# A third PSUM bank for one piece of the FFN's weights, and first rows turned tile by tile

### What does this kernel compute?

```python
x = x + attn_a(layernorm(x))   # 1: attention over 512 tokens, one head of 128
x = x + ffn(layernorm(x))      # 2: 16 experts, the best 4 of each token
x = x + attn_b(layernorm(x))   # 3: a Mamba2 layer
x = x + ffn(layernorm(x))      # 4: the same experts again

# attn_a
q, k, v = split(x @ w_qkv.T)
out = softmax(q @ k.T / sqrt(8)) @ v
out = out @ w_proj.T + b_proj

# ffn, for each expert
h = t @ w1.T + b1
y = swiglu(h) @ w2.T + b2
acc = acc + route[..., None] * y
```

### Which lines change?

Piece 4 is turned in bank 6 in place of bank 7, on all three engines. Its transposes wait for the first batch's v to be evicted from bank 6, the second batch's projection of v waits for piece 4's low half, and piece 5 waits for the low half of piece 2, the last in bank 7 ahead of it (three pieces done, where it waited for five). Separately, the first batch's four transposes of normalised rows each wait for their own tile, where they waited for all four.

```diff
@@ -256,6 +256,7 @@
 
         PREP3 = 5
         PREP = ((0, 2), (2, 5), (7, 5))
+        PIECE_BANK = {1: 5, 3: 5, 4: 6}
         B1 = NH + NJ + 2
         PH = len(PE_TILES)
 
@@ -672,7 +673,7 @@
                 if not isinstance(b, int) or b >= len(PREP) or k >= PREP[b][1]:
                     return
                 n = PREP[b][0] + k
-                at = bank(5 if n in (1, 3) else 7)
+                at = bank(PIECE_BANK.get(n, 7))
                 quad = n % 4
                 experts = slice(4 * quad, 4 * quad + 4)
                 if n < NE // 2:
@@ -681,7 +682,7 @@
                     eng.activation(w1_hi[:, experts, :], at.rearrange("d (e i) -> d e i", e=4),
                                    ACT.Copy).then_inc(prep2_hi, 1)
                 elif n < NE // 2:
-                    eng.activation(w2_hi[:, experts, :], bank(7).rearrange("i (e h) -> i e h", e=4),
+                    eng.activation(w2_hi[:, experts, :], at.rearrange("i (e h) -> i e h", e=4),
                                    ACT.Copy, scale=(LIMIT + 1.0) / ALPHA).then_inc(prep2_hi, 1)
                 elif n < NE // 2 + PH:
                     j = n - NE // 2
@@ -1157,7 +1158,7 @@
                     eng.tensor_tensor(w1_lo[:, experts, :], at.rearrange("d (e i) -> d e i", e=4),
                                       w1_hi[:, experts, :].bitcast(F32), ALU.subtract).then_inc(prep2_sb, 1)
                 elif n < NE // 2:
-                    eng.scalar_tensor_tensor(out=w2_lo[:, experts, :], in0=bank(7).rearrange("i (e h) -> i e h", e=4),
+                    eng.scalar_tensor_tensor(out=w2_lo[:, experts, :], in0=at.rearrange("i (e h) -> i e h", e=4),
                                              scalar=(LIMIT + 1.0) / ALPHA, in1=w2_hi[:, experts, :].bitcast(F32),
                                              op0=ALU.mult, op1=ALU.subtract).then_inc(prep2_sb, 1)
                 elif n < NE // 2 + PH:
@@ -1563,9 +1564,12 @@
                            stop=True).then_inc(S1["scores"], 1)
 
             def xn_turn(b):
-                wait(eng, S1["xn"], NT * b + NT)
+                if b:
+                    wait(eng, S1["xn"], NT * b + NT)
                 wait(eng, S1["q"], b)
                 for r in range(NT):
+                    if b == 0:
+                        eng.wait_ge(S1["xn"], r + 1)
                     mm = eng.transpose(bank(4)[:, r:SEQ:NT], xn[:, r, :], ident[:, :])
                 mm.then_inc(S1["xnT_ps"], 1)
 
@@ -1577,6 +1581,8 @@
                 wait(eng, S1["xnT"], b + 1)
                 wait(eng, S1["x1"], b - 1)
                 wait(eng, S1["v"], b)
+                if b == 1:
+                    eng.wait_ge(prep2_sb, 5)
                 for t in range(NT):
                     mm = eng.matmul(bank(6)[:, t * D:(t + 1) * D], xnT[:, par, t * P:(t + 1) * P], wvT, start=True, stop=True)
                 mm.then_inc(S1["v_ps"], 1)
@@ -1630,14 +1636,18 @@
                 if not isinstance(b, int) or b >= len(PREP) or k >= PREP[b][1]:
                     return
                 n = PREP[b][0] + k
-                at = bank(5 if n in (1, 3) else 7)
+                at = bank(PIECE_BANK.get(n, 7))
                 if n == 0:
                     eng.wait_ge(w_one, 16)
                 if n == NE // 4:
                     eng.wait_ge(w_ffn, 32)
                 if n == 2 or n == 3:
                     wait(eng, prep2_sb, n - 1)
-                elif 1 < n <= NE // 2:
+                elif n == 4:
+                    wait(eng, S1["v"], 1)
+                elif n == 5:
+                    wait(eng, prep2_sb, 3)
+                elif 5 < n <= NE // 2:
                     wait(eng, prep2_sb, n)
                 if n < NE // 2:
                     rows = (w1_rows, w2_rows)[n // 4]
```

### Where does the old version spend its time?

One profiled execution on the slowest core, in us unless ns is written; L12 is line 12 of the kernel. 1 busy time (PEld: TensorE's weight loads), 2 busy tenths in 40 slices (PEclk: granted clock), 3 DMA queues, 4 the chain that ended last, 5 costly groups with the idle time before them and its releaser, 6 DMA issues.

```text
span 726.4 us, 13037 instructions
## 1 busy us (share of the span) xinstructions
PE 707.4 (97%) x3800; PEld 575.9 (79%) x3800; DVE 625.1 (86%) x1503; ACT 574.9 (79%) x1097; POOL 240.9 (33%) x389
## 2 busy tenths in 40 slices
PE   6899999999999999999999999999999999999998
PEld 4678788788788877778888888888868887887886
DVE  3678887999999989967689899899889989998996
ACT  2676777988988899777777777777778889888885
POOL 1355464000003200015757767767660000610000
PEclk9999999999999999999999999999999999999999
DMA  8000012655455445400000000000165555555661
GB/s 254 25 2 3 5 37 73 225 182 180 174 180 191 169 175 179 147 0 2 1 1 1 4 3 1 9 4 1 32 201 189 175 194 193 205 190 168 224 193 56
DMA packets 29380, 77.19 MB, mean 106 GB/s; under 512 B 4899, under 2 KB 9726, under 8 KB 29310
## 3 DMA queue, kind: packets, MB, share of 16 engines
q1 hardware_dynamic: 28980, 76.29, 31.0%
q10 hardware_dynamic: 330, 0.08, 0.0%
HBM read 73.73 MB, written 2.62 MB: 105 GB/s over the span
## 4 chain that ended last, share of the span: by engine, by line
PE 49%; DVE 2%; issue 1%; POOL 1%; ACT 1%; DVEq 0%; POOLq 0%; ACTq 0%
PE ps L1685 4%; PE ps L1687 4%; PE ps L1686 4%; PE ps L1717 4%; PE ps L1718 4%; PE ps L1719 4%; PE ps L1933 3%; PE ps L1739 3%; PE ps L1740 3%; PE ps L1741 3%; PE ps L1956 2%; PE ps L1991 2%; PE ps L1942 2%; PE ps L1968 1%; PE ps L1948 1%
## 5 line engine op out<-in xcount | busy, mean ns | idle before, releaser
L711 ACT ACTIVATE s_ring<-ps,b1T 128x512 f32<-128x512 f32 x256 | 171.3, 687 | 36.3 <-PE ps L1719 35.0
L1182 DVE SCALAR_TENSOR_TENSOR s_ring<-s_ring,top_col,r_all 128x1024 f32<-128x1024 f32 x128 | 165.7, 1295 | 19.6 <-ACT s_ring L711 18.8
L1194 DVE TENSOR_TENSOR s_lo<-s_ring,s_hi 128x1024 fp32r<-128x1024 f32 x126 | 153.4, 1218 | 1.9 <-ACT s_hi L717 1.9
L717 ACT ACTIVATE s_hi<-s_ring 128x1024 fp32r<-128x1024 f32 x128 | 135.1, 1055 | 9.1 <-DVE s_ring L1182 8.2
L1685 PE MATMUL ps<-s_hi,w_hi 128*128 128x512 f32 x256 | 101.7, 397 | 2.2 <-DVE s_lo L1194 2.1
L1717 PE MATMUL ps<-ffn_hi,w_hi 128*128 128x512 f32 x256 | 103.6, 405 | 0.2 <-ACT s_ring L711 0.2
L1687 PE MATMUL ps<-s_hi,w_lo 128*128 128x512 f32 x256 | 101.3, 396 | 0.0
L1719 PE MATMUL ps<-ffn_hi,w_lo 128*128 128x512 f32 x256 | 101.1, 395 | 0.0
L1718 PE MATMUL ps<-ffn_lo,w_hi 128*128 128x512 f32 x256 | 101.1, 395 | 0.0
L1686 PE MATMUL ps<-s_lo,w_hi 128*128 128x512 f32 x256 | 100.8, 394 | 0.0
L1685 PEld LDWEIGHTS ps<-s_hi,w_hi 128*128 128x128 f32 x256 | 48.1, 188 | 16.6 <-DVE s_lo L1194 5.6
(11 more groups left out here) (265 smaller groups left out, 1550.9 us busy)
## 6 DMA issues: line engine op xcount, KB each, us to landing
r_all<-route_dram SPq DMA_DIRECT2D x128, 512.0 KB, 3.9
out_dram<-X SPq DMA_DIRECT2D x7, 256.0 KB, 4.6
X<-in_L_attn_a_x_dram SPq DMA_DIRECT2D x1, 1536.0 KB, 9.3
rows_f<-route_dram SPq DMA_DIRECT2D x48, 32.0 KB, 3.0
w_rows<-in_L_ffn_mlp_w_dram SPq DMA_DIRECT2D x1, 1024.0 KB, 7.9
route_dram<-route_cols SPq DMA_DIRECT2D x64, 8.0 KB, 1.5
X<-in_L_attn_a_x_dram SPq DMA_DIRECT2D x2, 256.0 KB, 5.6
ssm_rows<-in_L_attn_b_W_in_dram SPq DMA_DIRECT2D x1, 384.0 KB
```

Of the source, the lines that this page charges most:

```text
L711: eng.activation(s_ring[q % NR][:, e % 2, :], h_bank(F, b, e), ACT.Silu, bias=b1T[:, e:e + 1], scale=ALPHA).then_inc(F["act"], 1)
L717: eng.activation(s_hi[q % NR][:, :, :], s_ring[q % NR][:, :, :], ACT.Copy).then_inc(F["hi"], 1)
L1182: eng.scalar_tensor_tensor(out=s_ring[q % NR][:, :, :], in0=s_ring[q % NR][:, :, :], scalar=top_col[:, 0:1], in1=r_all[q % NR][:, :, :], o ...
L1194: eng.tensor_tensor(s_lo[q % NR][:, :, :], s_ring[q % NR][:, :, :], s_hi[q % NR][:, :, :].bitcast(F32), ALU.subtract).then_inc(F["lo"], 1)
```

### What were the times without the change?

| | |
|---|---|
| time, median of 3 runs | 727.11 us (726.46 to 727.13) |
| profiled execution: time / span | 728.14 us / 726.4 us |
| TensorE (PE) busy | 707.4 us, 97% of the span |
| VectorE (DVE) busy | 625.1 us, 86% |
| ScalarE (ACT) busy | 574.9 us, 79% |
| GpSimd (POOL) busy | 240.9 us, 33% |
| PE, waits in the attention stage: for DVE's low half of a piece (L1157) | 2.3 us, once |
| PE, waits in the attention stage: for DVE's normalised rows (L1058) | 1.8 us, once |
| PE, waits in the attention stage: for ACT's attention rows (L651) | 0.7 us, once |

### What happened to the run time?

About level: a run takes 0.19% less time than it did.

The changed kernel took 726.5 us (median of 22 runs, 725.22 to 727.56); the kernel before, run beside it on the same chips, 727.74 us (22 runs, 726.46 to 729.86). The ratio is 0.9981, 95% interval 0.9974 to 0.9987, or 1.38 us less (0.95 to 1.89 us of 727.74 us). The forecast of 725.6 us against 727.11 us was a ratio of 0.9979.

What follows compares the result with a forecast made beforehand. The prediction took TensorE to set the pace of the attention stage where the change acts. From 727.11 us it subtracted 1.34 us for piece 4 and 0.15 us for the first rows, giving 725.6 us, range 724.7 to 726.8 us.

Steps and rivals of the forecast that it cites:

- the main cause: Attention stage, TensorE: piece 4 in bank 6 fills the 2.27 us gap, so the first probabilities-v product starts 1.34 us earlier.
- one shared bank and one shared counter: Attention stage: why piece 4's transposes wait 2.27 us for piece 3's low half, though their matrix is already in SBUF.
- 0.15 us for the first rows turned tile by tile: Kernel start: three of four transposes leave a 1.12 us path; gain 0 to 0.4 us, likeliest 0.15 us.
- almost no slack in which the gain could be lost: After the attention-stage gap: TensorE has almost no later idle time that could swallow the 1.34 us gained.
- The rival: Second batch's v projection holds TensorE until piece 4 is evicted and split: 3 us stall, about 728.6 us; slower chance 0.04.

### Why was the prediction right, and where its steps were not?

**Right: the main cause.** The kernel took 1.38 us less, and the cause is TensorE's wait of 2.27 us ahead of piece 4's transposes, which the change takes away. I forecast 1.34 us from it, reading that the first product of probabilities and v could start where piece 4 used to, as both waited for the same low half of piece 3. Measured from the first probability turn to that product: 4.22 us before, 2.93 us after, so 1.29 us. Measured from the end of piece 3's low half, the product came 1.49 us behind it before and 0.15 us after: 1.34 us, as forecast. With piece 4 in bank 6 alone, nothing else changed, it was 2.93 us from the first probability turn too, and the kernel took 0.9981 of the time before (0.9970 to 0.9992), the ratio of the whole change (0.9981, 0.9974 to 0.9987).

**Right, and more so than I used it: "one shared bank and one shared counter".** It was mostly the counter. Piece 4 waited for four low halves, the last of which had been in another bank. Asking for three, with piece 4 left in its old bank, cut the same stretch by 1.32 us (3.78 to 2.46 us, against the kernel with only the first rows turned tile by tile, whose start was equally slow), gave 0.2 us back at the next piece, and took 0.9987 of the time before (0.9977 to 0.9998). That the bank adds 0.2 us is read from traces alone; the times do not tell the two apart.

**Wrong in a small term: 0.15 us for the first rows turned tile by tile.** I had read that the query product follows the row of vectors, which waits for a DMA, and should have held to it: zero. Alone, that edit gave a ratio of 1.0010 (0.9997 to 1.0023), no gain and no loss clear of noise. The rows were turned at 7.34 us in place of 8.04 us, and TensorE then waited 1.11 us for the DMA in place of 0.28 us. The trace after seemed to show a gain of 0.46 us there, since TensorE's products quickened earlier; but two executions of the same unchanged kernel before differ by 1.02 us in that stretch (5.22 and 4.20 us from query product to first scores). It is a matter of the execution.

**Wrong: "almost no slack in which the gain could be lost".** In the trace 0.43 us are given back in the first FFN, where TensorE waits for a low half at 261.77 us. GpSimd's chain of small router operations takes 11.0 us in the changed kernel and 8.3 us before; it holds VectorE for 0.37 us, and TensorE's wait comes 35 us later, in each of the five executions with the longer chain and in none of the five with the shorter one. The chain was 11.0 us in both profiled executions of the changed kernel and with bank 6 alone, the lower count alone and the turn alone, and 8.3 us in two executions of the kernel before and in three with extra transposes or a longer wait. So it goes with the kernel; why an edit on other engines at 8 to 25 us sets it stays open. It is not the earlier start of piece 4, as the turn alone has it as well.

**Not foreseen: the idle wait could also cost clock.** Of 50 executions of the kernel before with a listed clock, 10 took 729.6 us or more, all at a mean granted clock of 0.998 and no other so low; of 45 with piece 4 early, none. In one comparison that ran two kernels with piece 4 early beside three with the wait, it was 15 of 54 with the wait and none of 22 without. When that wait was made longer, to 3.57 us, the granted clock behind it fell to 0.50 of full, 1.2 GHz, and the products with v took 1.91 us in place of 1.06 us. The Trainium skill, TensorE: Matmul & The Clock Gate, section "Why this matters for your kernels", asks to leave no long idle gaps between bursts of matmuls, as the clock otherwise drops to half; the longer wait shows it. That the 2.27 us wait of the kernel before does it in some executions is not shown by a trace of one: it rests on their clock and time. With that wait filled by transposes none of 11 executions was slow, but of the kernel before only one of 14 was beside it, so this hardly tests it.

**The sum.** 1.29 us gained and 0.43 us given back leave 0.9 us in the traces; the times give 1.38 us (0.95 to 1.89 us). The falls of the clock that no longer come add to the trace's figure, by an estimate from those executions 10/50 of 2.1 us, 0.4 us, but only 0.1 us if the one of 22 executions over 729.5 us that the kernel before had beside the change itself is taken. So the forecast of 1.49 us was near, though beyond its main term not by its own terms: it counted 0.15 us that did not come and left out both the 0.43 us given back and the clock, and that these nearly cancel is luck. How the last tenths divide is not settled, with a start that scatters by 1 us.

**The rival did not come.** The way to slower was a v projection held up by piece 4. Its low half ended at 23.46 us and the projection started at 25.11 us.

### What carries over to other kernels?

Where one counter serves several buffers, work out for each wait which increment frees this buffer: here a wait for four in place of three cost over 1 us, and a further bank was worth only 0.2 us on top, by the traces. What a changed engine order is worth ends at the next wait on the same producer, so look for that instruction first. A wait of a few microseconds on TensorE may cost more than its length in some executions; compare the granted clocks of all runs, not only the one that was profiled.

### What did the runs show of the hardware?

The time at which TensorE's products quicken at the start differs between executions of one program: transposes go from 421 to 273 ns at 15.4 us in one and at 13.6 us in the other of the kernel before, and over the ten profiled executions at 12.9 to 16.7 us, and no earlier in the three with the first rows turned early (14.6, 16.1 and 16.7 us). The granted clock in the record is 1.00 on both sides of this step, so that it is a step of the clock is not shown by the record. The Trainium skill, TensorE: Matmul & The Clock Gate, section "What's actually happening", says that the number of products at the low clock varies from run to run of one kernel; it gives 500 ns to either side for the transition, and the two executions here lie 1.8 us apart, so the measurement goes further.

GpSimd's operations on 128x4 elements, 0.20 us in the attention stage (at 40.92 us before), took up to 2.28 us in the first FFN beside a busy VectorE, in one of two patterns that repeat to 0.01 us within a kernel and change with an edit elsewhere. In both kernels the first of them begins 0.16 us behind a VectorE instruction that reads two SBUF tensors. Before, it ends at 217.51 us, 0.06 us after that instruction (216.20 + 1.25 = 217.45 us); in the changed kernel it ends at 217.15 us, 0.05 us after the next instruction of that sort (215.88 + 1.22 = 217.10 us), as if it had waited for one more. The Trainium skill, GPSIMD Engine Reference, section "Specifications", says that GpSimd shares its SBUF interfaces with VectorE and contends with its instructions in a two-port mode or with two SBUF inputs. These rows agree with that, but no run here separates the cause.
